# A graph network on one core: gathers in three batches, statistics and key splitting at other places, node rows normalised on ScalarE

## What was changed

The keys come in three batches: 2, 8 and 15 gathers (1, 4 and 8 pairs of tiles) in place of 4 and 21. The layer norm's statistics move on VectorE from before pair 0 to behind it, together with a reduction that checks the order of the edges. The splitting of the second batch's keys also stands behind pair 0, and pair 1 waits for all gathers. The codes of the last batch are made behind pair 1, and they are split behind pair 2. The normalised rows and their high half move from GpSimd to ScalarE, between its moves of pairs 0 and 1; the low half moves from GpSimd to VectorE, behind pair 1.

```diff
...
 SAMPLES = KW // STEP
 HB = -(-SAMPLES // GR)
 KEY_BITS = 14
-FIRST = 2
+CUTS = (0, 1, 5, M)
 SC = 512
 SIZES = [min(SC, NP - c) for c in range(0, NP, SC)]
 NS = len(SIZES)
...
         at_least = [tile16[:, :].bitcast(F16), weigh[:, 0, :], weigh[:, 1, :], slot16[:, :].bitcast(F16)]
 
         names = """edges_in consts_in order_in loaded zeros_set keys_made order_made keys_out row_ready slots_in0
-            slots_in halves_made halves_ready hist_ready hist_done found_sb tot_psum totals_sb before_psum kt_psum
+            slots_in1 slots_in2 halves_made halves_ready hist_ready hist_done found_sb tot_psum totals_sb before_psum kt_psum
             kt_copied codes_made inv_made inv_psum inv_sb inv_written inv_read atl_made bet_zero
-            bet_in c4_psum c4_copied tile_hot oh_ready ps_ready evacuated tile_stored0 tile_stored1 dve_step pool_step
+            bet_in c4_psum c4_copied tile_hot oh_ready ps_ready evacuated tile_stored0 tile_stored1 dve_step
             ln_var ln_std shift_made rows_ready hi_ready lo_ready x_clear x_back sm_psum mean_ready sg_psum sg_sq
             sg_out sg_ssq sg_max sg_std sg_done bn_var bn_std tin_psum tin_copied tout_psum tout_hi tout_done h_scaled
             ln_rows ln_hi ln_lo tln_psum tln_copied s_psum s_out a_loaded0 a_loaded1 a_loaded2 a_loaded3 th_psum th_hi
...
 
             return [(a, min(a + 4, m1)) for a in range(m0, m1, 4)]
 
-        key_turns = turns(0, FIRST) + turns(FIRST, M)
-        G1, G2 = len(turns(0, FIRST)), len(key_turns)
+        key_turns = [t for m0, m1 in zip(CUTS, CUTS[1:]) for t in turns(m0, m1)]
+        G = [sum(a < cut for a, b in key_turns) for cut in CUTS]
         block = ctx.enter_context(nc.Block())
 
 
...
             for q in range(Q):
                 pool.indirect_dma_start(sloti[:, q * SLOTS:(q + 1) * SLOTS], None,
                                         runs, bass.IndirectOffsetOnAxis(ap=row_at[:, q:q + 1], axis=0))\
-                    .then_inc(s["slots_in0" if q < 2 * FIRST else "slots_in"], 16)
-
-            pool.wait_ge(s["shift_made"], 1)
-            for q in range(Q):
-                ins = pool.tensor_scalar(rows[:, q, :], xr[:, q, :], rstd[:, q:q + 1], shift[:, q:q + 1], ALU.mult, ALU.add)
-            ins.then_inc(s["pool_step"], 1)
-            pool.wait_ge(s["pool_step"], 1)
-            pool.tensor_single_scalar(flat_rows, flat_rows, 0.0, ALU.max).then_inc(s["rows_ready"], 1)
-            pool.wait_ge(s["rows_ready"], 1)
-            pool.tensor_copy(half_flat(hi0), flat_rows).then_inc(s["hi_ready"], 1)
-            pool.wait_ge(s["hi_ready"], 1)
-            pool.tensor_tensor(half_flat(lo0), flat_rows, half_flat(hi0), ALU.subtract).then_inc(s["lo_ready"], 1)
+                    .then_inc(s["slots_in%d" % (q // 2 >= CUTS[1]) if q // 2 < CUTS[2] else "slots_in2"], 16)
+
             pool.wait_ge(s["sm_psum"], NS)
             pool.memset(xr[:, N // P, :], 0.0).then_inc(s["x_clear"], 1)
 
...
                     ins.then_inc(s["kt_psum"], 1)
 
             pe.wait_ge(s["codes_made"], 1)
-            turn_keys(0, G1)
+            turn_keys(0, G[1])
 
             def build(it2, first=False, halves=(0, 1)):
 
...
                         ins.then_inc(s["ps_ready"], 1)
 
             build(0, True)
-            with pe.Fori(1, NG // 4 + 1) as it2:
-                build(it2)
-            pe.wait_ge(s["codes_made"], 2)
-            pe.wait_ge(s["kt_copied"], G1)
-            turn_keys(G1, G2)
-            with pe.Fori(NG // 4 + 1, NG // 4 * FIRST) as it2:
+            for n in (1, 2):
+                with pe.Fori(NG // 4 * (n - 1) + (n == 1), NG // 4 * n) as it2:
+                    build(it2)
+                pe.wait_ge(s["codes_made"], n + 1)
+                pe.wait_ge(s["kt_copied"], G[n])
+                turn_keys(G[n], G[n + 1])
+            with pe.Fori(NG // 4 * 2, NG // 4 * 3) as it2:
                 build(it2)
             pe.wait_ge(s["inv_made"], 1)
             for i in range(2):
                 ins = pe.transpose(B[0:Q, 6, i * P:(i + 1) * P], inv_any[i][:, :], ident)
             ins.then_inc(s["inv_psum"], 1)
-            with pe.Fori(NG // 4 * FIRST, NG // 4 * (M - 1)) as it2:
+            with pe.Fori(NG // 4 * 3, NG // 4 * (M - 1)) as it2:
                 build(it2)
             for it2 in range(NG // 4 * (M - 1), NG // 4 * (M - 1) + FEW_IT):
                 build(it2, halves=(0,))
...
                     act.activation(slot16[:, a * P:b * P], B[:, 4 + g % 2, 0:(b - a) * P], ACT.Copy)\
                        .then_inc(s["kt_copied"], 1)
 
-            keys_from(0, G1)
-            act.wait_ge(s["ln_var"], 1)
-            act.activation(rstd[:, :], mv[:, :, 1], ACT.Sqrt).then_inc(s["ln_std"], 1)
+            keys_from(0, G[1])
             def move(m, half, g, halves=2):
 
                 act.wait_ge(s["ps_ready"], m * NG + (g + 1))
...
 
             for g in range(NG):
                 move(0, 0, g)
-            for g in range(4):
+            act.wait_ge(s["ln_var"], 1)
+            act.activation(rstd[:, :], mv[:, :, 1], ACT.Sqrt).then_inc(s["ln_std"], 1)
+            act.wait_ge(s["shift_made"], 1)
+            for q in range(Q):
+                if q == 8:
+                    keys_from(G[1], G[2])
+                ins = act.activation(rows[:, q, :], xr[:, q, :], ACT.Relu, bias=shift[:, q:q + 1], scale=rstd[:, q:q + 1])
+            ins.then_inc(s["rows_ready"], 1)
+            act.wait_ge(s["rows_ready"], 1)
+            act.activation(half_flat(hi0), flat_rows, ACT.Copy).then_inc(s["hi_ready"], 1)
+            for g in range(NG):
                 move(1, 1, g)
-            keys_from(G1, G2)
-            for g in range(4, NG):
-                move(1, 1, g)
+            keys_from(G[2], G[3])
+            act.wait_ge(s["tile_stored0"], 16)
+            for g in range(NG):
+                move(2, 0, g)
             act.wait_ge(s["inv_psum"], 1)
             act.activation(inv_anyT, B[0:Q, 6, 0:2 * P], ACT.Copy).then_inc(s["inv_sb"], 1)
-            with act.Fori(1, M // 2) as m2:
+            act.wait_ge(s["tile_stored1"], 16)
+            for g in range(NG):
+                move(3, 1, g)
+            with act.Fori(2, M // 2) as m2:
                 for half in range(2):
                     act.wait_ge(s["tile_stored%d" % half], m2 * 16)
                     for g in range(NG):
...
                                               op0=ALU.mult, op1=ALU.mult))
                 link(dve.tensor_tensor(weigh[:, 0, at], weigh[:, 0, at], weigh[:, 1, at], ALU.subtract))
 
-            norm_stats(0, Q)
-            dve.wait_ge(s["slots_in0"], 2 * FIRST * 16)
-            slot_codes(0, FIRST)
-            norm_roots(0, Q)
-            slot_parts(0, FIRST, G1)
+            dve.wait_ge(s["slots_in0"], 2 * CUTS[1] * 16)
+            slot_codes(0, CUTS[1])
+            slot_parts(0, CUTS[1], G[1])
 
             def pair(m, its=4):
 
...
                                              in1=two[:, :, :, 0, :], op0=ALU.mult, op1=ALU.add).then_inc(s["oh_ready"], 1)
 
             pair(0)
+            norm_stats(0, Q)
+            norm_roots(0, Q)
+            dve.wait_ge(s["order_made"], 1)
+            link(dve.tensor_reduce(flags[:, 0:1], order, AX.X, ALU.max))
+            dve.wait_ge(s["slots_in1"], 2 * (CUTS[2] - CUTS[1]) * 16)
             norm_scales(1, 0, Q, H_SCALE)
-            dve.wait_ge(s["slots_in"], (Q - 2 * FIRST) * 16)
-            slot_codes(FIRST, M)
+            slot_codes(CUTS[1], CUTS[2])
+            slot_parts(CUTS[1], CUTS[2], G[2])
+            dve.wait_ge(s["slots_in2"], (Q - 2 * CUTS[2]) * 16)
             pair(1)
-            slot_parts(FIRST, M, G2)
+            slot_codes(CUTS[2], M)
+            dve.wait_ge(s["hi_ready"], 1)
+            dve.tensor_tensor(half_flat(lo0), flat_rows, half_flat(hi0), ALU.subtract).then_inc(s["lo_ready"], 1)
+            pair(2)
+            slot_parts(CUTS[2], M, G[3])
             link(dve.tensor_single_scalar(valid, unlike, float(1 << KEY_BITS), ALU.is_lt))
             slot_v = valid.rearrange("p (q j) -> p q j", j=SLOTS)
             dve.tensor_reduce(flags[:, 1:2], slot_v[:, 0:Q, SLOTS - 1], AX.X, ALU.max)
...
             link(dve.tensor_single_scalar(inv_any[0][:, :], tot[:, :], 1.0, ALU.max))
             link(dve.reciprocal(inv_any[0][:, :], inv_any[0][:, :]))
             dve.tensor_single_scalar(inv_any[1][:, :], tot[:, :], 1.0, ALU.min).then_inc(s["inv_made"], 1)
-            dve.wait_ge(s["order_made"], 1)
-            link(dve.tensor_reduce(flags[:, 0:1], order, AX.X, ALU.max))
-            with dve.Fori(2, M - 1) as m:
+            with dve.Fori(3, M - 1) as m:
                 pair(m)
             pair(M - 1, its=FEW_IT)
             dve.wait_ge(s["evacuated"], ALL_G)
```

## The program it belongs to

```python
h = jnp.maximum(_layernorm(x, axis=-1), 0.0)
x = x + sage_batchnorm_sage(h, edge_index, ...)     # agg = segment_sum(h[src], dst); mean = agg / count
h = jnp.maximum(_layernorm(x, axis=-1), 0.0)
for _ in range(3):                                  # gated graph network
    t = einsum('nd,kod->kno', h, W_et) + b_et[:, None, :]
    a = segment_sum(t[etypes, src], dst)
    h = gru_cell(a, h)
return x + sigmoid([h, features] @ i_w.T + i_b) * (h @ j_w.T + j_b)
```

## Where the time went without the edit

| | |
|---|---|
| time, median of 3 runs | 1574.98 us (1573.94 to 1575.09) |
| profiled execution: its time, its span | 1572.98 us, 1571.1 us |
| PE busy | 1328.5 us (85%) |
| DVE busy | 618.3 us (39%) |
| ACT busy | 410.4 us (26%) |
| POOL busy | 88.5 us (6%) |

### One profiled run, no edit

How to read it: one execution, slowest core, us unless ns; L and a number is a source line. 1 busy time by engine, 2 the same in 40 slices (tenths; PEclk the granted TensorE clock), 3 DMA queues, 4 the chain that set the end, 5 groups by cost and what they waited for, 6 DMA issues and landing times.

```text
span 1571.1 us, 25634 instructions
## 1 busy us (share of the span) xinstructions
PE 1328.5 (85%) x9675; PEld 770.9 (49%) x9675; DVE 618.3 (39%) x1496; ACT 410.4 (26%) x912; POOL 88.5 (6%) x60
## 2 busy tenths in 40 slices
PE   4223444489989699999999899999998999999996
PEld 3122434444434355555555555555555555555553
DVE  7599999938776411111111111111112111111113
ACT  0445899812213411111111111111112111111111
POOL 3890000000000000000000000000000000000000
PEclk9975555589999699999999999999999999999997
DMA  4221433350100143333331333333332333333301
GB/s 133 99 84 62 190 167 167 167 209 1 42 0 1 64 187 126 124 126 124 124 124 47 126 125 125 125 125 125 125 125 94 139 125 123 123 126 124 122 25 42
DMA packets 21160, 173.29 MB, mean 110 GB/s; under 512 B 2208, under 2 KB 5625, under 8 KB 8201
## 3 DMA queue, kind: packets, MB, share of 16 engines
q1 hardware_dynamic: 20329, 172.08, 28.7%
q0 software_dynamic: 800, 0.82, 0.2%
HBM read 129.89 MB, written 43.00 MB: 110 GB/s over the span
## 4 chain that ended last, share of the span: by engine, by line
PE 80%; DVE 10%; issue 4%; POOL 2%; DMA 1%; ACT 1%; DVEq 1%; SPq 0%; ACTq 0%
PE banks L540 50%; PE banks L376 6%; PE banks L500 4%; PE banks L501 4%; PE banks L555 4%; DVE d_work L984 3%; POOL d_wide L303 2%; PE banks L563 2%; PE banks L564 2%; DVE d_work L987 2%; DVE d_work L883 1%; PE banks L566 1%; PE banks L565 1%; PE banks L433 1%; PE banks L515 1%
## 5 line engine op out<-in xcount | busy, mean ns | idle before, releaser
L540 PE MATMUL banks<-d_wide,d_rows 128*128 128x512 fp8e4 (+1 forms) x3750 | 819.4, 376 | 1.3 <-ACT d_wide L755 1.0
L540 PEld LDWEIGHTS banks<-d_wide,d_rows 128*128 128x128 f16 x3750 | 369.5, 99 | 395.7 <-issue 1.8
L376 PE MATMUL banks<-d_work 64*128 64x63 f16 x3136 | 108.0, 236 | 145.7 <-DVE d_work L987 143.4
L1151 DVE SCALAR_TENSOR_TENSOR d_work<-banks,d_bias,d_work 128x128 f32<-128x128 f32 (+1 forms) x75 | 26.0, 347 | 498.6 <-ACT d_work L812 498.6
L673 ACT ACTIVATE d_blk<-banks 128x800 uint16<-128x800 f32 (+1 forms) x200 | 165.7, 828 | 54.8 <-PE banks L376 54.8
L376 PEld LDWEIGHTS banks<-d_work 64*128 64x128 f16 x3136 | 89.8, 122 | 164.5 <-ACT d_wide L674 121.2
L811 ACT ACTIVATE d_work<-banks,d_brz 128x128 f32<-128x128 f32 (+1 forms) x75 | 27.4, 365 | 536.3 <-PE banks L566 536.3
L883 DVE TENSOR_TENSOR d_work<-d_lanes,d_lane 128x2048 f16<-128x2048 int16 x100 | 121.1, 1211 | 0.0
L1143 DVE SCALAR_TENSOR_TENSOR d_blk<-banks,d_blk 128x128 f32 x72 | 21.0, 292 | 234.0 <-ACT d_blk L800 234.0
L800 ACT ACTIVATE d_blk<-banks 128x128 f32 x72 | 20.0, 278 | 247.6 <-PE banks L548 247.6
L555 PE MATMUL banks<-d_wide,d_w 128*128 128x128 f32 (+1 forms) x600 | 80.7, 278 | 0.0
(11 more groups left out here) (190 smaller groups left out, 1082.8 us busy)
## 6 DMA issues: line engine op xcount, KB each, us to landing
d_wide<-adj SPq DMA_DIRECT2D x73, 1600.0 KB, 6.8
adj<-d_blk SPq DMA_DIRECT2D x12, 3200.0 KB, 9.6
d_blk<-d_inv_dram SPq DMA_DIRECT2D x2, 1600.0 KB, 9.2
adj<-d_blk SPq DMA_DIRECT2D x1, 1600.0 KB, 14.8
out<-d_xr SPq DMA_DIRECT2D x6, 256.0 KB
d_w<-weights SPq DMA_DIRECT2D x1, 1088.0 KB
d_wide<-dst_r SPq DMA_DIRECT2D x2, 408.0 KB, 4.9
d_wide<-src_r SPq DMA_DIRECT2D x1, 408.0 KB, 5.0
```

The lines of the kernel that those rows point to most:

```text
L376: ins = pe.matmul(B[:, 2 * j + h, i * HQ:(i + 1) * HQ], oh_low[64 * h:64 * h + 64, buf, r // 2, :, r % 2], oh_high[64 * h:64 * h + 64, buf ...
L540: ins = pe.matmul(B[:, bank, 0:K * few], part[:, q, :], a4[:, :, :, q, 0:few], start=q == 0 and part is hi, stop=q == last_q and part is lo)
```

## Measured

Change in run time: -1.4%.

The kernel went from 1575.03 us to 1554.01 us (medians of four runs each; 1573.94 to 1577.59 before, 1552.98 to 1554.28 after). The ratio is 0.9863, 95% interval 0.9846 to 0.988: 1.4% faster.

The account below looks back on a forecast made before the run. VectorE was taken to bound the kernel until all adjacency tiles exist, TensorE's aggregation behind it keeping its work. Savings of 5 + 1 + 13 = 19 us before pair 3 gave 1556 us, range 1550 to 1563.

Parts of the forecast that it names:

- VectorE sets the pace until all tiles exist, and the aggregation keeps its length: Before the aggregation: one-hot steps of 2.26 us, 18.1 us a pair, set the pace; VectorE's savings before pair 3 shorten the kernel.
- Most of the gain comes from key splitting that no longer runs beside GpSimd's normalisation: Between pair 1 and pair 3, outside pair 2: 26.9 us of work, about 22 of it splitting, becomes about 14.
- 13 us between the end of pair 1 and pair 3: Gain from codes 2.3, low half 3.4, splitting about 4, validity and counts 3.8 us; pair 3 starts near 128.5.
- Pair 1 starts 5 us sooner, at about 78.3 us: Wait for gathers ahead of pair 1: the last lands near 78 us, against a start at 83.37 before.
- the tenth gather would be the one held during pair 0, with fifteen to come: Gathers beside pair 0: held until about 56.7 us, then fifteen at 1.25 us and a landing of about 2 us.
- Pair 1 is 1 us shorter without GpSimd: Pair 1's one-hots on VectorE run free of GpSimd and take 1 us less.
- The sum, 19 us and 1556 us: Whole kernel: 5 + 1 + 13 = 19 us saved before pair 3, giving 1556 us.
- The way to end slower: Gathers held about 1 us each more (15 us), half-clock stretch in aggregation some 20 us: about 1591 us; slower 0.03.

## Afterwards

### Why the prediction was right, and where it was not exact

**VectorE sets the pace until all tiles exist, and the aggregation keeps its length.** Right. A step of one-hots takes 2.26 us before and after. The aggregation started 18.2 us sooner, and what lies behind its first product took 1249.5 us before and 1249.2 after.

**Most of the gain comes from key splitting that no longer runs beside GpSimd's normalisation.** Right, and the main cause of the outcome. Before, three VectorE operations of 1408 columns took 8.62, 3.16 and 6.55 us, in step with three operations of GpSimd of 8.45, 3.02 and 6.38 us; without GpSimd such an operation takes 0.53 us. With the normalisation back on GpSimd, everything else as after the change, the kernel took 1574.16 us, and with it moved off GpSimd alone, everything else as before, 1558.08 us, against 1576.40 us of the kernel before on the same chip. The gain was put at 13 us between the end of pair 1 and pair 3. It was 13.8: 26.9 us of work outside pair 2 became 13.1 (codes 1.9, low half 3.4, splitting 3.9, validity and counts 3.9).

**Pair 1 starts 5 us sooner, at about 78.3 us.** It was 3.1 us sooner, at 80.25. This is the term that was mis-sized. The step that failed was that the tenth gather would be the one held during pair 0, with fifteen to come. Ten is what the twelfth, held before, gives when pair 0 starts 2.7 us (two gathers) sooner. After the change the eighth was held, for 16.35 us, and 17 were left: two more gathers of 1.25 us, 2.5 us. Another 0.4 us went to two gathers that were slower beside VectorE's codes and splitting, and 0.9 came back, since pair 0 ended at 55.8 us and not at 56.7. A gather started before the one-hots of pair 0 or within about their first microsecond went through; which of the later ones is caught varies. After the change it was one that started 2.6 us behind the start of pair 0; before, one that started as late went through in 1.96 us, and the next, 4.9 us behind, was held.

**Pair 1 is 1 us shorter without GpSimd.** Right, and 1.3 us of the gain: 19.4 us before, 18.1 after.

**The sum, 19 us and 1556 us.** By the trace it is 3.1 + 1.3 + 13.8 = 18.2 us, 0.8 less than forecast, and the two profiled executions differ by 18.7 us. The medians differ by 21.0, because the profiled execution of the kernel before, 1572.98 us, was shorter than all of its other runs. What those 2 us are, no trace shows, and the forecast had no term for them.

**The way to end slower**, gathers held by statistics and splitting too and another stretch at half clock. Neither came. Beside the statistics the gathers kept 1.25 us; two of them, beside VectorE's codes and splitting, took 1.19 and 1.09 us instead of 0.94. Behind the start of the aggregation the granted clock (2.4 GHz there) falls in the same places as before, some 18 us sooner with the work: the longest stretch at 0.50 (1.2 GHz), some 25 us, lies in 525 to 550 us before and in 505 to 530 us after.

**What the change left lying.** The wait for all gathers ahead of pair 1 costs: without it, in one run, the kernel took 1547.62 us, 6.4 us less.

### What to carry to other kernels

Lay the timelines of VectorE and GpSimd side by side before an operation is called slow: one that lasts many times what the same operation lasts elsewhere in the trace, and ends with an operation of GpSimd, is waiting for it, and the cure is to give GpSimd's work to an engine beside which it is not held, here ScalarE for 13 us in a stretch in which it had nothing else to do. Moving such work in time only changes the victim: placed beside one-hots instead of key splitting it cost the same 20 us. Gathers issued by GpSimd stop beside VectorE's one-hots as long as these run without a pause, while beside its statistics they kept their pace: count how many get away before such work starts, and don't let later work wait for gathers that it does not need.

### What the runs showed of the hardware

- A gather issued by GpSimd was held for as long as VectorE ran one-hots without a pause: 14.10 us before, 16.35 after, over some 30 to 35 VectorE instructions in a row. It ended about 0.8 us after the one-hots did or, with pair 1 started sooner, after a pause of 2.66 us in them began; and with all gathers ahead of the one-hots none of the 25 was held. Statistics directly behind the one-hots did not hold it. The Trainium skill, page "SBUF — State Buffer", section "SBUF: two separate sides", tells of something like it, transfers that look blocked by VectorE because GpSimd can't write their descriptors while an operation of VectorE uses both pairs of ports. Its section "Who interferes with whom" has a plain `tensor_tensor` as not having stalled a transfer; the one-hots here are tensor-by-tensor operations with both inputs in SBUF, and the measurement decides: 16.35 us for a gather that needs 0.94. Which part of the gather waits, what it reads from SBUF or what it writes, stays open.
- In the other direction VectorE waited for long GpSimd operations, splitting keys or making one-hots: an operation of 0.37 us took 8.26 beside one of 8.31. Short ones cost less, but not evenly: before the change the 25 scalings of 128 columns made a step of pair 1 only 0.1 to 0.2 us longer, while with the normalisation put back in the new order the first one-hot operation that met them took 6.25 us instead of 0.38.
- The clock granted to TensorE read 0.50 (1.2 GHz) from 100 to 318 us before the change, and 1.00 (2.4 GHz) from 100 to 300 us after it. It made no difference: with the normalisation moved off GpSimd alone it read 0.50 again and the steps were 2.26 us as well, and with the normalisation put back it read 1.00 in a kernel of 1574.16 us. Of 13 executions of the kernel before, three had a mean clock of 0.978 and took 1575.9 to 1576.5 us, and ten had 0.903 to 0.906 and took 1574.4 to 1578.6. The reading itself is doubtful for that stretch: the first products of the aggregation came 0.43 us apart in both kernels, and 0.215 us apart some microseconds later. The mean clock, 0.904 before and 0.978 after, is thus no cause of the gain.
